# Two cross attentions: order of the query projection's handovers, and seven more filler products at two waits

**Trace summary.** One profiled execution on the slowest core, in us unless ns is written; L12 is line 12 of the kernel. 1 busy time (PEld: TensorE's weight loads), 2 busy tenths in 40 slices (PEclk: granted clock), 3 DMA queues, 4 the chain that ended last, 5 costly groups with the idle time before them and its releaser, 6 DMA issues.

```text
span 192.5 us, 4208 instructions; the slowest of 8 cores (190.0 to 192.5 us)
## 1 busy us (share of the span) xinstructions
PE 170.2 (88%) x1595; PEld 93.9 (49%) x1595; DVE 115.9 (60%) x322; ACT 124.5 (65%) x218; POOL 81.5 (42%) x194
## 2 busy tenths in 40 slices
PE   7999798979785989999879996989879999999983
PEld 2576354536365545445348544433335644454552
DVE  2788978653354897884273567332755987822341
ACT  3478566566454669768457797786847397785550
POOL 8188888249990153228930005849200332210000
PEclk9999999999999999999999997599978999999999
DMA  4952000028994700000000000039000000000001
GB/s 88 213 163 15 3 8 1 6 87 235 158 174 100 269 0 0 0 3 2 5 2 0 0 0 3 0 112 136 3 0 0 3 3 0 0 7 0 0 3 34
DMA packets 7741, 8.84 MB, mean 46 GB/s; under 512 B 3490, under 2 KB 5730, under 8 KB 7714
## 3 DMA queue, kind: packets, MB, share of 16 engines
q1 hardware_dynamic: 6562, 5.98, 12.9%
q0 software_dynamic: 992, 2.36, 6.6%
q10 hardware_dynamic: 160, 0.16, 0.5%
HBM read 7.48 MB, written 0.98 MB: 44 GB/s over the span
## 4 chain that ended last, share of the span: by engine, by line
PE 56%; DVE 18%; DMA 11%; ACT 10%; issue 3%; SPq 1%; DVEq 0%
PE ps L706 12%; DMA chk<-ctx_all 10%; PE ps L663 6%; PE ps L635 6%; DVE mx L1516 6%; PE ps L505 4%; ACT probs L1204 3%; PE ps L510 2%; PE ps L877 2%; PE ps L825 2%; PE ps L746 2%; PE ps L649 2%; PE ps L883 2%; PE ps L893 1%; DVE mx L1522 1%
## 5 line engine op out<-in xcount | busy, mean ns | idle before, releaser
L1204 ACT ACTIVATE probs<-ps 128x1024 f32<-128x1024 f32 (+3 forms) x51 | 45.7, 908 | 16.8 <-PE ps L683 10.9
L1516 DVE TENSOR_REDUCE mx<-ps 128x1 f32<-128x512 f32 x64 | 40.3, 683 | 9.7 <-PE ps L635 9.6
L505 PE MATMUL ps<-mask_qk,identb 128*128 128x512 bf16 x93 | 24.3, 396 | 0.0
L635 PE MATMUL ps<-ks_c,qc 128*128 128x512 bf16 x64 | 22.3, 386 | 1.3 <-DVE mx L1516 0.7
L418 POOL CAST nat<-mx 128x4 bf16<-128x4 f32 x16 | 3.2, 202 | 44.5 <-DVE mx L1516 44.5
L706 PE MATMUL ps<-probs,v_c 128*32 128x256 f32 x256 | 19.2, 389 | 0.3
L663 PE MATMUL ps<-qc,ks_c 128*128 128x256 bf16 x128 | 19.3, 273 | 0.0
L1531 DVE RECIPROCAL rden<-ps 128x8 f32<-128x8 f32 x20 | 4.1, 205 | 23.7 <-PE ps L825 23.4
L663 PEld LDWEIGHTS ps<-qc,ks_c 128*128 128x128 bf16 x128 | 11.3, 98 | 5.0 <-issue 1.6
L505 PEld LDWEIGHTS ps<-mask_qk,identb 128*128 128x128 bf16 x93 | 9.4, 102 | 8.1 <-issue 1.5
L706 PE MATMUL ps<-probs,v_a 128*32 128x256 f32 (+1 forms) x192 | 12.2, 371 | 1.0 <-ACT probs L1204 0.9
(11 more groups left out here) (311 smaller groups left out, 354.2 us busy)
## 6 DMA issues: line engine op xcount, KB each, us to landing
chk<-ctx_all SPq DMA_DIRECT2D x1, 1344.0 KB, 19.8
chk<-x_all SPq DMA_DIRECT2D x1, 1024.0 KB, 8.7
ks_c<-parts_k_c POOLq DMA_DIRECT2D x8, 128.0 KB, 7.0
parts_k_c<-parts_ck POOLq DMA_DIRECT2D x2, 384.0 KB, 3.5
f2w<-w_f SPq DMA_DIRECT2D x1, 576.0 KB, 5.3
f1w<-w_f SPq DMA_DIRECT2D x1, 512.0 KB, 5.8
ks_c<-parts_k_c POOLq DMA_DIRECT2D x8, 64.0 KB, 7.8
rows<-bias_rows SPq DMA_DIRECT2D x1, 320.0 KB, 4.6
```

The source lines that it names most:

```text
L505: nc.tensor.matmul(bank(b), identb[:, :], mask_qk[:, :, :].rearrange("p a b -> p (a b)"), start=True, stop=True)
L635: return nc.tensor.matmul(o, pair_of(h)[base:base + n, qt * P:(qt + 1) * P], k_stack[k][base:base + n, h * SC:(h + 1) * SC], start=True, s ...
L1204: nc.scalar.activation(to, what_in, ACT.Exp, scale=SCALE, bias=eps_col[:, 2:3] if c.kind == "hyper" else 0.0).then_inc(A["exp"], 1)
L1516: return nc.vector.tensor_reduce(mx[:, f:f + 1], src, AX.X, ALU.max, negate=True)
```

**Timings so far.**

| what | value |
|---|---|
| time, median of 3 runs | 193.83 us (193.76 to 194.96) |
| the profiled execution: its time / span of its slowest core | 194.27 / 192.5 us |
| busy: PE, DVE, ACT, POOL | 88%, 60%, 65%, 42% |
| chain that ended last, by engine | PE 56%, DVE 18%, DMA 11%, ACT 10%, issue 3% |
| spans of cores 0 to 7 | 191.8, 192.5, 191.0, 190.0, 190.1, 190.0, 191.1, 191.4 us |
| mean granted clock of cores 0 to 7 | 0.973, 0.973, 0.991, 1.000, 1.000, 0.988, 0.991, 0.982 |
| granted clock of core 1 at 118 to 120, 120 to 124, 124 to 126 us | 0.55, 0.50, 0.74 |
| granted clock of core 1 at 140 to 142, 142 to 144, 144 to 146 us | 1.00, 0.53, 0.62 |
| 18 clock products of core 1 from 111.05 us, before a1's turns | 4.05 us, 0.225 each |
| transposes ahead of c1's projection, core 1 | 140.32 us, 0.44 us for both |

**Computes.**

```python
x = x + _L0_attn_ref(_layernorm(x), ...)            # a0
x = x + _L0_xattn_ref(_layernorm(x), ctx_768, ...)  # c0
x = x + _L0_ffn_ref(_layernorm(x), ...)             # f1
x = x + _L1_attn_ref(_layernorm(x), ...)            # a1
x = x + _L1_xattn_ref(_layernorm(x), ctx_768, ...)  # c1
x = x + _L1_ffn_ref(_layernorm(x), ...)             # f2
# a cross attention, 16 heads of 8:
q = (x @ Wq + bq).reshape(B, N, 16, 8)
k = (y @ Wk + bk).reshape(B, M, 16, 8)
v = (y @ Wv + bv).reshape(B, M, 16, 8)
attn = softmax(einsum('bnhd,bmhd->bhnm', q, k) / sqrt(8))
out = einsum('bhnm,bmhd->bnhd', attn, v)
```

**Change tried.**

- `xT_act` stands ahead of `norm_act` for c0 and c1, so ScalarE copies xT before it takes the root.
- The projection writes its second tile to bank 1 instead of bank 0, each tile raises its own count, and VectorE waits for each tile by itself.
- The stacks of the 8 pairs go to five groups instead of four: the first pair alone to bank 7, the second alone to bank 1, and then two each to banks 2, 3 and 0. ScalarE copies five groups, and the score fills wait for the group they read.
- The clock products ahead of a1's turns go from 18 to 25, those ahead of c1's transposes from 20 to 27.

```diff
-WARM = dict(a0=11, a1=18, c1=6)
-STACK_BANK = (1, 2, 3, 0)
+WARM = dict(a0=11, a1=25, c1=6)
+STACKS = ((7, 1), (1, 1), (2, 2), (3, 2), (0, 2))
-NORM_WARM = dict(f1=5, a1=12, c1=20, f2=6)
+NORM_WARM = dict(f1=5, a1=12, c1=27, f2=6)
...
                 for j in range(TILES):
-                    last = nc.tensor.matmul(bank(0)[:, j * P:(j + 1) * P], xT[:, j * P:(j + 1) * P], w_q[:, i, :],
-                                            start=True, stop=True)
-                last.then_inc(query[k]["mm"], 1)
+                    nc.tensor.matmul(bank(1 if j else 0)[:, 0:P], xT[:, j * P:(j + 1) * P], w_q[:, i, :], start=True, stop=True)\
+                        .then_inc(query[k]["mm"], 1)
...
-                for b, at in enumerate(STACK_BANK):
-                    for i in range(2):
+                pair = 0
+                for at, n in STACKS:
+                    for i in range(n):
                         for j in range(TILES):
-                            h = j * 16 + 4 * b + 2 * i
+                            h = j * 16 + 2 * (pair + i)
...
                     last.then_inc(J["tp"], 1)
+                    pair += n
...
-                        if c.kind == "cross" and i % 8 == 0:
-                            pe.wait_ge(query[k]["ev"], i // 8 + 1)
+                        if c.kind == "cross" and i in (0, 4, 8, 16, 24):
+                            pe.wait_ge(query[k]["ev"], (0, 4, 8, 16, 24).index(i) + 1)
...
-                for b, at in enumerate(STACK_BANK):
-                    act.wait_ge(J["tp"], 4 * r + b + 1)
-                    nc.scalar.activation(qc[:, b * 512:(b + 1) * 512], bank(at), ACT.Copy).then_inc(J["ev"], 1)
+                pair = 0
+                for b, (at, n) in enumerate(STACKS):
+                    act.wait_ge(J["tp"], len(STACKS) * r + b + 1)
+                    nc.scalar.activation(qc[:, pair * S:(pair + n) * S], bank(at)[:, 0:n * S], ACT.Copy).then_inc(J["ev"], 1)
+                    pair += n
...
+                xT_act("c1")
                 norm_act("c1")
-                xT_act("c1")
...
+            xT_act("c0")
             norm_act("c0")
-            xT_act("c0")
...
-                dve.wait_ge(J["mm"], r + 1)
                 for j in range(TILES):
-                    nc.vector.scalar_tensor_tensor(f_q[:, j, :], bank(0)[:, j * P:(j + 1) * P], rs[:, j:j + 1],
+                    dve.wait_ge(J["mm"], TILES * r + j + 1)
+                    nc.vector.scalar_tensor_tensor(f_q[:, j, :], bank(1 if j else 0)[:, 0:P], rs[:, j:j + 1],
```

More of the change, by code:

```diff
@@ L775, in attention_pe @@
                         if c.kind == "cross" and i == 0:
-                            pe.wait_ge(query[k]["ev"], 4)
+                            pe.wait_ge(query[k]["ev"], len(STACKS))
                         if c.kind == "cross" and i % 2 == 0:
@@ L1004, in general_pe @@
                     stacks_pe("c0", r)
-                    pe.wait_ge(query["c0"]["ev"], 4 * (r + 1))
+                    pe.wait_ge(query["c0"]["ev"], len(STACKS) * (r + 1))
                     pe.wait_ge(gen["k_in"], KEY_RUNS * r)
```

**Predicted.** The slowest core sets the end, through chain stretches where engines wait in turn and two waits after which TensorE's clock falls. Clock 1.5, c1 1.1 and c0 0.6 sum to 3.2 us off 193.83: 190.6 us, range 189.2 to 192.6.

**Outcome.** Run time went down by 1.2%.

The changed kernel took 191.82 us (median of 4 runs, 190.71 to 193.01) against 194.16 for the kernel before in the same runs: ratio 0.9882, 95% interval 0.984 to 0.9923. Compared once more later, in more runs on one chip, it took 191.11 us against 193.81: ratio 0.986, 0.9821 to 0.9899.

What follows compares the result with a forecast made beforehand.

Steps and rivals of the forecast that it cites:

- ScalarE copies the transposed state (xT) before it takes the root: Second cross attention c1: xT could be copied from about 140.85 instead of 141.24 us, 0.4 us won.
- VectorE waits for the first projected tile alone: c1's projection: the first tile need not wait for the second, about 0.35 us of the 0.83 us projection won.
- A first stack copy of half a bank and two products less ahead of it: c1's stacks: both bring the first score fill forward by 0.35 us.
- c1 in all: Second cross attention: its three gains together, 1.1 us, all on the chain.
- The six products behind the projection: c1: the 1.1 us was claimed unless these products hold the stacks up.
- c0: First cross attention: same steps, but on core 1 only the smaller first copy counts; 0.6 us over the cores.
- The clock: Waits ahead of a1's turns and c1's transposes: added products nearly fill them, 1.5 us won.
- The rival: a1's and c1's waits: added products at 0.46 us each push both stages back 3.1 us; slower by over 1%, chance 0.03.
- The forecast of over 1% faster: Whole kernel: faster by over 1%, given a chance of 0.80.
- some fall may remain: Clock: on one of eight cores, so 1.5 of the 2.5 us between core 1 and core 3 counted as won.

**Why the prediction was right in its sum, and which terms were mis-sized.**

The main cause of the gain is the shorter query path of the two cross attentions: without any added product the cores at full clock went from 190.1 to 188.2 us and the kernel took 0.9905 of the time before. The second is the clock: the products alone took the share of cores with a mean clock of 0.995 or more from 60 of 152 to 71 of 72 and the slowest core of a run from 191.9 to 190.7 us in the median. The core counts are clear; in time the products alone gave a ratio of 0.9965 (0.9925 to 1.0004), so the size of this part is less sure than that of the first.

- **ScalarE copies the transposed state (xT) before it takes the root, forecast 0.4 us in c1:** 0.45 measured (from transposes to copy 0.92 us before, 0.47 after). Right. Changed alone, in both cross attentions, it brought cores at full clock to 189.4 us.
- **VectorE waits for the first projected tile alone, forecast 0.35:** 0.23 measured (0.84 to 0.61 us). The forecast was taken as nearly half of a 0.83 us projection, which on that core ran partly at half clock; at full clock the projection takes 0.71 us.
- **A first stack copy of half a bank and two products less ahead of it, forecast 0.35:** 0.27 measured (from stacks to first score fill 1.16 to 0.89 us).
- **c1 in all, forecast 1.1:** 0.92. The six products behind the projection did not hold the stacks up; at full clock they take 1.46 us.
- **c0, forecast 0.6 us because the context's DMA holds the stacks on core 1:** this term was too small. On a core with its context there in time c0 gained 0.92 us too, and the end is the slowest of eight cores, of which few are held up long: in the changed kernel's profile two. Of them core 2 also lost the clock there; core 4 waited 1.97 us for the context, needed 5.72 us instead of 4.75 and ended at 189.5 us.
- **The clock, forecast 1.5 us:** too large; the products lowered the slowest core by 1.05 us on top of the shorter path. I took 1.5 of the 2.5 us between one core that had fallen twice and one that had not, 192.5 and 190.0 us, where the slowest core of the kernel before has 191.9 us in the median of 19 runs and the shorter path by itself brought falls down too. As the slowest core sets the time, one core that still falls keeps a run from gaining the rest.
- **The rival, added products at half clock that overrun the waits by 3.1 us (195.9 us in all; with the 0.6 us of c0, which it left out, 195.2 by its own terms):** it did not occur. The 25 products take 5.56 us (0.22 each, full clock) and end 0.30 us before the turns can start, c1's transposes start 0.22 us after VectorE's last write with 27 products as with 20, and cores at full clock have 190.2 us with the added products and 190.1 without.

The sum was forecast as 3.2 us (190.6 us). The first comparison showed 2.3, the second 2.7. That the sum came so near is in part luck: c0 was forecast 0.3 us too small, and this made up for half of what the clock (0.45) and c1 (0.18) were forecast too large. The forecast of over 1% faster is met by both ratios, but the interval of the first, 0.984 to 0.9923, reaches past 1%. In two of the first comparison's four runs one core had a mean clock of 0.991 (spans 190.6 and 191.1 us; the profile of the first shows half clock for a stretch in c0), which the forecast had allowed for only as "some fall may remain" within the clock's term. The other two runs took 190.71 and 191.21 us, so that such falls explain most of the distance to 190.6 us, though one later run had its slowest core, 190.7 us, at a mean clock of 1.000, and why is open. The falls are not caused by the wait for the context's DMA alone, since with that wait moved behind the first fill a core fell at the same place. What decides which core falls there was not settled.

**What to carry to other kernels.**

In a chain in which engines hand small tiles to each other, read the starts of the steps on a core that had the full clock, and ask of each step what it really waits for: a copy behind an unneeded root, a second tile, the second half of a bank. Each of these was 0.2 to 0.45 us, and on cores at full clock the two stretches' 0.92 us reached the end as 1.9 us, without loss. With eight cores, count in how many of them a rare event such as a fall of the clock occurs, and weigh it by the slowest core of a run: one profile of one core makes such an event look larger than it is. Fill a wait only up to its idle time, measured from the trace (here 7 products of 0.22 us into 1.8 and 1.5 us); what more products would cost was not run.

**What the runs showed of the hardware.**

- TensorE's clock after the same idle wait is not the same on each core. With the shorter path and 18 products, 1.82 us idle at a1's turns, five of eight cores fell to 0.50 and three did not, all on the same program. In c0 one core fell after 1.64 us idle and another, in the same execution, kept 1.00 after 1.97 us. The Trainium skill, "TensorE: Matmul & The Clock Gate", Part 1 (The HAM clock gate), says that the default state is throttled and activity releases the throttle, at 1.2 and 2.4 GHz, and that the time of the release varies from run to run. The traces agree on the two levels: six products took 2.77 us (0.46 each) at a granted clock near 0.5, six others 1.46 us (0.24 each) at 1.00. They agree on the release too: a fallen core had TensorE busy for all of 120 to 124 us, at 0.50 and then 0.63, before it was back at 1.00. How the release varies between runs is not shown here.
- A fall costs less than its length at half clock suggests. With the shorter path alone core 1 was at or near 0.50 for about 6 us and lost 1.6 us between a1's and c1's transposes against a core that kept the clock (31.46 and 29.86 us), where half of 6 us would be 3. That part of what TensorE did there was not on the path is my reading and not shown.
- c1's falls went away without added products: four of eight cores before, one with the copy's order alone, none with the whole path, in one profile each. Over all counted runs cores at 0.995 or more went from 60 of 152 to 46 of 72 with the copy's order alone and to 34 of 56 with the whole path. Why a shorter path keeps the clock I have only argued from less idle time (0.47 us ahead of the projection is gone from the rows) and not isolated.
